# A graph attention kernel: one of the 25 gathered slots of each odd chunk comes from one-hot matmuls on an SBUF table

**Profile.** The page is one execution under the profiler, slowest core; times in us unless marked ns, Lnnn a source line. Parts: engine busy times, 40 slices in busy tenths (PEclk is TensorE's granted clock), DMA queues, the critical chain, the costliest instruction groups (busy, mean ns, idle before and its releaser), DMA issues.

```text
span 4226.6 us, 43637 instructions
## 1 busy us (share of the span) xinstructions
PE 784.0 (19%) x3577; PEld 765.8 (18%) x3577; DVE 2334.2 (55%) x3208; ACT 1297.9 (31%) x927; POOL 3162.0 (75%) x3343
## 2 busy tenths in 40 slices
PE   4202121212121212121212121111121121212110
PEld 4202121212121212121212121111121121212110
DVE  7115555556565656565656565656565555555553
ACT  3202333333232333232323232323232323233320
POOL 6777777777777777777777777777777777777757
PEclk7555555555555555555555555555555555555555
DMA  7404444444444444444444444454545454545444
GB/s 206 151 11 140 132 156 133 149 140 152 138 153 137 150 141 146 143 144 147 145 145 145 145 136 154 132 158 132 158 132 158 132 158 132 157 133 157 132 143 144
DMA packets 245762, 602.25 MB, mean 142 GB/s; under 512 B 129213, under 2 KB 153884, under 8 KB 228652
## 3 DMA queue, kind: packets, MB, share of 16 engines
q1 hardware_dynamic: 125560, 371.43, 24.6%
q0 software_dynamic: 108160, 224.91, 21.0%
q10 hardware_dynamic: 11700, 3.09, 0.4%
HBM read 361.50 MB, written 237.62 MB: 142 GB/s over the span
## 4 chain that ended last, share of the span: by engine, by line
POOL 44%; issue 23%; DMA 12%; ACTq 7%; SPq 7%; DVE 5%; PE 2%; ACT 1%; POOLq 0%; DVEq 0%
POOL rows L477 41%; DMA rows<-table,src_c 6%; DMA src_c<-in_src 5%; ACTq L677 5%; SPq L405 4%; POOL seeds L480 2%; ACTq L671 1%; POOL dump L477 1%; SPq L399 1%; PE banks L572 1%; DVE xn L840 1%; SPq L432 1%; PE banks L565 1%; DMA dump<-running,last_idx 0%; DVE top L903 0%
## 5 line engine op out<-in xcount | busy, mean ns | idle before, releaser
L477 POOL DMA_INDIRECT rows<-table,src_c x3033 | 2866.4, 945 | 931.3 <-issue 908.4
L611 PE MATMUL banks<-wscore,feat_c 128*128 128x8 f32 x3250 | 714.4, 362 | 3192.2 <-DVE banks L985 3170.5
L611 PEld LDWEIGHTS banks<-wscore,feat_c 128*128 128x128 f32 x3250 | 702.6, 331 | 3204.2 <-DVE banks L985 3013.6
L903 DVE TENSOR_TENSOR_SCAN sums<-fade_w,banks 128x3432 f32<-128x3432 f32 (+1 forms) x126 | 913.4, 7249 | 4.3
L686 ACT ACTIVATE expd<-expo 128x100 f32<-128x100 f32 (+1 forms) x126 | 36.0, 286 | 2462.5 <-DVE expo L970 2462.5
L702 ACT ACTIVATE dump<-sums 128x3300 f32<-128x3300 f32 (+1 forms) x126 | 774.0, 6143 | 0.3 <-DVE sums L903 0.3
L985 DVE TENSOR_TENSOR banks<-rows,banks 128x3300 f32<-128x3300 f32 (+2 forms) x126 | 743.7, 5903 | 0.0
L954 DVE TENSOR_TENSOR att<-att,own 128x4 f32<-128x4 f32 x92 | 15.5, 169 | 1070.9 <-DMA rows<-table,src_c 1070.9
L694 ACT ACTIVATE fade_w<-fade 128x3432 f32<-128x3432 f32 (+1 forms) x126 | 383.3, 3042 | 81.3 <-DVE fade L979 81.3
L955 DVE TENSOR_TENSOR att<-att,rows 128x100 f32<-128x100 f32 (+2 forms) x126 | 40.9, 324 | 396.7 <-DMA rows<-table,src_c 396.6
L477 POOL DMA_INDIRECT dump<-running,last_idx x98 | 99.9, 1020 | 31.7 <-issue 28.3
(11 more groups left out here) (147 smaller groups left out, 782.3 us busy)
## 6 DMA issues: line engine op xcount, KB each, us to landing
running<-dump SPq DMA_DIRECT2D x124, 1700.0 KB
feat_c<-in_feats SPq DMA_DIRECT2D x125, 832.0 KB
own<-table SPq DMA_DIRECT2D x6016, 0.5 KB
own<-table ACTq DMA_DIRECT2D x5760, 0.5 KB
rows<-table,src_c POOLq DMA_INDIRECT x3033, 2.5
rows<-in_x SPq DMA_DIRECT2D x21, 448.0 KB, 3.9
table<-tab SPq DMA_DIRECT2D x14, 462.0 KB, 5.2
out<-fade_w SPq DMA_DIRECT2D x14, 448.0 KB, 4.6
```

Of the source, the lines that this page charges most:

```text
L477: return pool.indirect_dma_start(to, None, rows_of, bass.IndirectOffsetOnAxis(ap=idx, axis=0))
L611: last = pe.matmul(banks[:, 7, SCORES + i * 2 * H:SCORES + (i + 1) * 2 * H], feat_c[:, b, i, :], wscore[:, :, :].rearrange("p a h -> p (a ...
L903: return dve.tensor_tensor_scan(dst_ap, factors, plus, 0.0, ALU.mult, combine)
```

**Starting point.**

| what | value |
|---|---|
| time, median of 3 runs | 4226.31 us (4222.46 to 4226.39) |
| profiled execution: its time, its span | 4229.0 us, 4226.6 us |
| POOL busy | 3162.0 us, 75% |
| DVE busy | 2334.2 us, 55% |
| ACT busy | 1297.9 us, 31% |
| PE busy | 784.0 us, 19% |
| granted TensorE clock, mean | 0.509 |
| DMA | 602.25 MB, mean 142 GB/s |
| chain that ended last | POOL 44%, issue 23%, DMA 12%, ACTq 7%, SPq 7%, DVE 5% |

**Task.**

```
h = relu(layernorm(x)) @ W_node.T                      # [nodes, 4, 32]
e = edge_attr @ W_edge.T                               # [edges, 4, 32]
att = leaky_relu(sum(concat(h[src], h[dst], e) * a))   # [edges, 4]
m = max(segment_max(att, dst), 0)
ex = exp(att - m[dst])
denom = segment_sum(ex, dst) + (num_edges - deg) * exp(-m)
out = x + segment_sum(ex / denom[dst] * h[src], dst)
```

**Modification.**

- Of each odd chunk from 3 to 123 (LIFTS = 61 chunks) GpSimd gathers 23 slots where it gathered 24. The row of slot 23 (LIFT) is formed on TensorE: the whole table stands in SBUF as three bf16 parts whose sum is the f32 value (`parted`, 98 columns of 128 nodes), and one-hot tiles pick the rows: 98 x 3 matmuls of a 128x128 one-hot tile by 128x132, accumulated in one PSUM bank, spread over two chunks.
- VectorE makes the one-hot tiles, in two pieces a chunk, ahead of its wait for the gathered rows; ScalarE copies the result into `rows`.
- Before the loop SyncE loads the table back into SBUF in four stages, and VectorE splits it into the three parts.
- `sums`, `fade_w` and `dump` have one buffer instead of two, which makes room in SBUF; the product and the scan of the weighted sums are done in two halves of two heads each, since the terms may use only four PSUM banks. ScalarE empties chunk t's sums right after it (before: one chunk later), between two halves of its row fetches; SyncE's store stands between the two halves of its fetches.

```diff
+ARENA = 22604
+LIFT = CHUNK - 2
+PIECES = ((0, 25), (25, 50), (50, 74), (74, 98))
+BLOCK = 13
...
+    LIFTS = (T - 3) // 2
...
+        parted = arena[:, 0:PARTED].bitcast(BF16).rearrange("p (k a w) -> p k a w", k=KT, a=3)
+        one_hot = arena[:, PARTED:ARENA].bitcast(BF16).rearrange("p (b k e) -> p b k e", b=2, e=P)
...
+        H2 = H // 2
+        terms = psum[:, 0:H2 * HW * SLOTS].rearrange("p (h w s) -> p h w s", h=H2, w=HW)
...
+        lifted_at = (banks[:, 4, 0:W], banks[:, 6, 0:W])
+        lift_spread_at = banks[:, 5, 0:P]
...
+        def has_lift(t, b):
+            return b == 1 and not (isinstance(t, int) and (t < 3 or t > 2 * LIFTS + 1))
...
+            def stage(i):
+                lo, hi, to = staged_rows[i]
+                sp.dma_start(to[:, 0:(hi - lo) * W], table_v[:, lo:hi, :].rearrange("p k w -> p (k w)")).then_inc(stage_in if i < 3 else stage_end_in, 16)
...
             def load_chunk(t, b, before, r, turn):
                 at_least(sp, terms_ready, t - 1)
+                if b == 0 and not (isinstance(t, int) and (t < 2 or t >= 2 * LIFTS - 2)):
+                    load_lift(before + 1, 1 - r // 2)
...
+            def load_fetch_store(t, b, before, r, turn):
+                load_chunk(t, b, before, r, turn)
+                fetch_half(t, 0, r, turn)
+                if not (isinstance(t, int) and t < 2):
+                    store_running(t - 2)
+                fetch_half(t, 1, r, turn)
...
             def gather_chunk(t, b, before, r, turn):
+                if isinstance(t, int) and t == 1:
+                    pool.wait_ge(carries, 1)
                 pool.wait_ge(src_in[b], 16 * (before + 1))
                 pool.sem_inc(pool_past, 1)
                 last = isinstance(t, int) and t == T - 1
-                for c in range(CUT if last else CHUNK if own_of(t, r) is None else CHUNK - 1):
+                for c in range(CUT if last else CHUNK if own_of(t, r) is None else LIFT if has_lift(t, b) else CHUNK - 1):
                     gather(rows[:, b, c, :], table, src_c[:, b, c:c + 1]).then_inc(rows_in[b], 16)
...
+            def lift_part(t, b, i, bank):
+                pe.wait_ge(hot_made, 2 * t + i + 1)
+                first, end = PIECES[2 * b + i]
+                for k in range(first, end):
+                    for a in range(3):
+                        last = pe.matmul(lifted_at[bank], one_hot[:, i, k - first, :], parted[:, k, a, :], start=(k == 0 and a == 0), stop=(k == KT - 1 and a == 2))
+                last.then_inc(hot_used, 1)
+
+            def score_and_lift(t, b, before, r, turn):
+                score_chunk(t, b, before)
+                if isinstance(t, int) and t >= 2 * LIFTS:
+                    return
+                if b == 0:
+                    pe.wait_ge(lift_in[r // 2], 16 * (turn + 1))
+                    at_least(pe, hot_made, 2 * t)
+                    pe.matmul(lift_spread_at, ones[0:1, :], lift_row[0:1, r // 2, :], start=True, stop=True).then_inc(lift_spread, 1)
+                    at_least(pe, lift_taken, before - 1)
+                for i in range(2):
+                    lift_part(t, b, i, r // 2)
...
             def widen(t, b):
                 act.wait_ge(fade_ready, t + 1)
-                at_least(act, summed, t - 1)
+                at_least(act, summed, t)
...
+            def weigh_fetch_empty(t, b, before, r, turn):
                 exps(t, b)
                 widen(t, b)
+                if b == 0 and not (isinstance(t, int) and (t < 2 or t > 2 * LIFTS)):
+                    act.wait_ge(hot_used, 2 * t)
+                    act.activation(rows[:, 1, LIFT, :], lifted_at[1 - r // 2], ACT.Copy).then_inc(lift_taken, 1)
+                fetch_half(t, 0, r, turn)
                 empty(t, b, before, r, turn)
+                fetch_half(t, 1, r, turn)
...
+            for i, (lo, hi, rows_in_k) in enumerate(staged_rows):
+                if i < 3:
+                    dve.wait_ge(stage_in, 16 * 3)
+                else:
+                    dve.wait_ge(stage_end_in, 16)
+                for first in range(lo, hi, BLOCK):
+                    end = min(first + BLOCK, hi)
+                    left = psum[:, 0:(end - first) * W].rearrange("p (k w) -> p k w", w=W)
+                    link(node_step, dve.tensor_copy(left, rows_in_k[:, (first - lo) * W:(end - lo) * W].rearrange("p (k w) -> p k w", w=W)))
+                    link(node_step, dve.tensor_copy(parted[:, first:end, 0, :], left))
+                    link(node_step, dve.tensor_tensor(left, left, parted[:, first:end, 0, :], ALU.subtract))
+                    link(node_step, dve.tensor_copy(parted[:, first:end, 1, :], left))
+                    link(node_step, dve.tensor_tensor(parted[:, first:end, 2, :], left, parted[:, first:end, 1, :], ALU.subtract))
...
                 dve.tensor_tensor(att_t, banks[:, 7, SCORES + lo * H:SCORES + hi * H].rearrange("p (c h) -> p h c", h=H), tgt_t[:, :, 1:slots], ALU.add).then_inc(added, 1)
+                if not (isinstance(t, int) and t >= 2 * LIFTS):
+                    if b == 0:
+                        dve.wait_ge(lift_spread, before + 1)
+                    for i, (first, end) in enumerate(PIECES[2 * b:2 * b + 2]):
+                        at_least(dve, hot_used, 2 * t + i - 1)
+                        dve.tensor_tensor(one_hot[:, i, 0:end - first, :], lift_spread_at[:, None, :].to_broadcast([P, end - first, P]),
+                                          node_id[:, first:end, None].to_broadcast([P, end - first, P]), ALU.is_equal).then_inc(hot_made, 1)
                 dve.wait_ge(added, t + 1)
+                if has_lift(t, b):
+                    dve.wait_ge(lift_taken, before)
...
+                for half in range(2):
+                    of = slice(half * H2, (half + 1) * H2)
+                    if half:
+                        dve.wait_ge(half_summed, t + 1)
+                    dve.tensor_copy(terms_t[:, :, :, 0], sums_old[:, of, :, old])
+                    if own_j is not None:
+                        dve.tensor_tensor(terms_t[:, :, :, n], own_h[:, of, :], share_t[:, of, g:n].to_broadcast([P, H2, HW]), ALU.mult)
+                    product = dve.tensor_tensor(terms_t[:, :, :, 1:g + 1], rows_h[:, of, :, :], share_t[:, of, None, 0:g].to_broadcast([P, H2, HW, g]), ALU.mult)
+                    if half:
+                        product.then_inc(terms_ready, 1)
+                        dve.wait_ge(terms_ready, t + 1)
+                        scan(flat4(sums_t[:, of, :, :]), flat4(wide_t[:, of, :, :]), flat4(terms_t), ALU.add).then_inc(summed, 1)
+                    else:
+                        product.then_inc(half_terms, 1)
+                        dve.wait_ge(half_terms, t + 1)
+                        dve.wait_ge(fade_wide, t + 1)
+                        at_least(dve, dump_ready, t)
+                        scan(flat4(sums_t[:, of, :, :]), flat4(wide_t[:, of, :, :]), flat4(terms_t), ALU.add).then_inc(half_summed, 1)
```

More of the change, by code:

```diff
@@ L173, in gnn_kernel @@
         own_t = sb("own_t", [OWN, P], I32)
+        lift_f = sb("lift_f", [P, LIFTS + 1])
+        lift_t = sb("lift_t", [LIFTS + 1, P])
+        lift_row = sb("lift_row", [1, 2, P])
         own = sb("own", [P, OWN_A_ROUND, W])
@@ L183, in gnn_kernel @@
         fade = sb("fade", [P, 2, H, SLOTS])
[L184 to L192, removed]
@@ L193, in gnn_kernel @@
-        zeros = blank[:, :]
+        fade_w = sb("fade_w", [P, H, HW, SLOTS])
+        sums = sb("sums", [P, H, HW, SLOTS])
+        dump = sb("dump", [P, CHUNK, RW])
+        arena = sb("arena", [P, ARENA])
+        fade_flat = fade_w[:, :, :, :].rearrange("p h w s -> p (h w s)")
+        sums_flat = sums[:, :, :, :].rearrange("p h w s -> p (h w s)")
+        dump_flat = dump[:, :, :].rearrange("p c w -> p (c w)")
+        X_HALF = KT * D // 2
+        PROBE = GROUP * PIECE
+        TAB_AT = X_HALF + PROBES * PROBE
@@ new lines, in gnn_kernel @@
+        XN_AT = TAB_AT + TABS * GROUP * RW
+        assert XN_AT + 2 * GROUP * D <= ARENA
+        x_all = [rows[:, :, :, :].rearrange("p b c w -> p (b c w)")[:, 0:X_HALF], arena[:, 0:X_HALF]]
+        probe_rows = [arena[:, X_HALF + i * PROBE:X_HALF + (i + 1) * PROBE].rearrange("p (i e) -> p i e", e=PIECE).bitcast(I32)
+                      for i in range(PROBES)]
+        tab = arena[:, TAB_AT:XN_AT].rearrange("p (i k w) -> p i k w", i=TABS, k=GROUP)
+        xn = arena[:, XN_AT:XN_AT + 2 * GROUP * D].rearrange("p (b k d) -> p b k d", b=2, k=GROUP)
@@ new lines, in gnn_kernel @@
+        ht = sums_flat[:, 0:2 * GROUP * D].rearrange("p (b d) -> p b d", b=2)
+        in_part = fade_flat[0:QP, 0:QT * P // 2].bitcast(BF16).rearrange("p (q n) -> p q n", q=QT)
+        before_column = fade_flat[0:QP, QT * P // 2:QT * (P + KT + 1) // 2].bitcast(BF16).rearrange("p (q n) -> p q n", q=QT)
+        zeros = dump_flat[:, 0:RUN * H // ZERO_PARTS]
+        signs = dump_flat[:, RUN * H // ZERO_PARTS:RUN * H // ZERO_PARTS + 2 * PIECE].rearrange("p (b e) -> p b e", b=2)
```

(97 more changed lines are left out.)

43 lines of the change are left out of this document (17 added, 26 removed).

**Outcome.** The edit saved 1.7% of the run time.

The changed kernel takes 4156.52 us (median of 4 runs, 4155.29 to 4157.36), against 4226.35 us (4 runs) for the kernel before: ratio 0.9833, interval 0.9821 to 0.9844, about 70 us less.

A forecast was written before the change was run, and what follows sets the result against it. The loop was taken to be bound by GpSimd's issue of the gathers, 1.25 us each; 4226 - 76 + 5 + 2 for the end and small waits = 4157 us, range 4138 to 4210.

The forecast's parts named there:

- 61 x 1.25 = 76 us less: GpSimd's issue path in the loop: 61 gathers removed at 1.25 us each, 76 us less.
- 7 us back for the start, the end and small waits: Outside the gather saving: 5 us added at the start, 2 us for the end and small waits.
- The added work is hidden: In the loop: added work lies off GpSimd's path while it fits the waits, VectorE's being 12.0 us a chunk.
- Their price: VectorE's one-hot comparisons: 6,272 elements a partition and chunk at 1.1 ns each, 6.9 us a chunk.
- the room left: VectorE's wait for gathered rows: about 4 us a chunk left after the added work and 0.6 us shorter period.
- the halving of product and scan: VectorE in each chunk: product and scan done in halves cost under 1 us more.
- The price of a one-hot matmul: TensorE, 147 matmuls a chunk: 105 ns each at full clock, 15 us a chunk, 31 at half.
- The way to slower: TensorE's clock stays at 0.50, needs 37 us a chunk and sets the period: about 5,000 us; slower overall 0.11.
- The clock did rise, as forecast: TensorE in the loop: clock expected to rise from 0.5, since at half clock TensorE would never rest.
- The start and the end: Table splitting, about 75 us, falls into VectorE's idle time; 5 us allowed for queued loads, 2 for end and small waits.
- ScalarE's fetches just fit: ScalarE between widening and the next exponentials: two halves of 24 fetches should just fit.

**Why the prediction was right, and where steps of it missed.**

**Main cause: GpSimd issues 61 gathers fewer, and its issue of gathers sets the period of the loop.** The forecast was 4157 us from 61 x 1.25 = 76 us less and 7 us back for the start, the end and small waits; measured were 4156.52 us against 4226.35 us. In the traces GpSimd's gathers and the idle time before them fell from 3797.7 to 3722.9 us. With the 61 gathers put back and all the added work kept, the kernel took 1.0019 of the time of before (0.9833 with the change): the gain vanished whole. With only the rearrangement (single buffers, halves, new order of dump and store) it took 1.0014, so none of the gain lies there. The total came out within 1 us of the forecast partly by luck: the start came out 6.5 us below its term, the loop and the end some 5 us above theirs.

**The added work is hidden: right.** With no comparisons and no matmuls, and the gathers still left out, the ratio was 0.9844 against 0.9833, no difference beyond the intervals. VectorE's wait for gathered rows was 12 us in a chunk before (11.6 on average); two comparisons of 3,417 ns went into it. Their price was forecast at 6.9 us a chunk from a comparison of another shape at 1.1 ns an element, and was 6.8 us. Where that step was too rosy is the room left: the forecast said about 4 us, and it was 2.8 us a chunk (171 + 184 us over 126 chunks). The term that it had wrong is the halving of product and scan, put at under 1 us a chunk. With the rearrangement alone VectorE was busy 0.33 us a chunk more and waited 1.05 us a chunk more for the scores (136.4 us where it had been 4.3), 1.4 us together: 11.6 - 0.6 - 6.8 - 1.4 = 2.8 us. That wait for the scores is not room either, because TensorE starts the scores on VectorE's own signal: it stayed at 137.7 us when work was added. With each comparison done twice the kernel took 1.094 of the time of before (4633.51 us in one run), VectorE set the period, and the excess of 470 us over the changed kernel is the 820 us of added busy time less the 355 us of room.

**The price of a one-hot matmul: missed.** The forecast took 105 ns a matmul of 132 columns at full clock and twice that at half, from 20 matmuls of 99 columns at 90 ns in a stretch with granted clock 1.00 at the very start. Measured were 58.5 ns from start to start at granted clock 1.00 and 109 ns at 0.50 (all 17,934 of the trace), 10 to 11.3 us a chunk instead of 15 to 31. The row was misread: the 20 early matmuls started every 83 ns, 0.84 ns a column, and that is the pace of the lower level (109 ns for 132 columns, 0.83 ns a column), not of the full clock (0.44). The 1.00 beside them is no measured clock. The trace of the kernel before has no record of the granted clock before 33.9 us, and the view shows 1.00 where there is none. Seven equal matmuls took as long there as at a recorded 0.50 (1.00 shown at 26.45, 0.50 at 38.24 us):

```profile
26.45 1.73 PE L565 MATMUL banks<-ident,xn 128*128 128x128 f32 x7 [10.65 <-DVE xn L840]
38.24 1.76 PE L565 MATMUL banks<-ident,xn 128*128 128x128 f32 x7 [3.56 <-DVE xn L840]
```

So the forecast's full-clock price was really a half-clock price, and both of its prices were nearly twice too high. The Trainium skill, "TensorE: Matmul & The Clock Gate", section "Back-to-back issue gap", gives about 81 ns for a sustained pair of weight load and matmul of 128 columns; that would make 147 x 81 ns = 11.9 us a chunk as an estimate. The trace shows a lower figure for 132 columns at full clock, 58.5 ns, and the measurement decides.

**The way to slower was priced wrongly with it.** It said that TensorE at half clock would need 37 us a chunk and set the period, about 5,000 us. At the measured 109 ns, 147 matmuls are 16.0 us; with 5.7 us of scores and the 3.7 us that TensorE waits for the first comparison an estimate of 25.4 us, under the period of about 30 us. No run held the clock down, but with each matmul done twice they took 19.4 us a chunk, more than these 16.0, and the kernel 4219.64 us, not 5,000. The clock did rise, as forecast, though not because TensorE never rested; it rose in bursts with rests between them: 0.50 while the scores run and at the head of each burst of one-hot matmuls, 1.00 in its second half, 0.66 over the whole kernel. The 63 us that the doubled matmuls cost came as waits of VectorE: 206 us more for the scores, where TensorE paused 6 to 8 us once in four chunks, waiting for no engine, 174 us more for ScalarE's exponentials, and 315 us less for rows. In that kernel 6.42 MB of instructions were fetched on queue q8 instead of 0.28 MB; it counts 17 fetches in the other kernels with one-hot matmuls and 3 to 5 in those without. The Trainium skill, "Runtime: NRT & Kernel Launch", section "Instruction fetch mechanics", gives TensorE an instruction memory of 2,048 instructions, filled in blocks of 16 KiB. The loop body of four chunks has 4 x (147 + 26) x 2 = 1,384 matmuls and weight loads in the changed kernel and 2,560 with the matmuls doubled. The trace agrees in that 375 more fetches moved 6.14 MB, 16.4 KB each; that the memory's size is the threshold, or that the fetches make the pauses, is not shown by a run.

**The start and the end: both terms off, their sum near.** The forecast allowed 5 us for the loading and splitting of the table and 2 us for the end and small waits. The start was 1.5 us shorter by one trace of each kernel; it did not grow, since the splitting, 74 us of VectorE from 185 to 259 us, lies in a stretch where VectorE had idled 135 us for the seeds, while GpSimd scattered them. The end was 3.9 us longer, with the last products and scans in halves and the last exponentials behind ScalarE's copy of the sums. The loop gave 73.4 us of the 76: a gather took 946 ns where it took 945, about 3 us over 2,972 of them. In all 4.7 us of the 76 came back between the profiled executions, where 7 had been allowed.

**ScalarE's fetches just fit: right.** They stand between the widening and the next exponentials in two halves of 24; VectorE's wait for the exponentials went from 40.9 to 47.6 us in the whole kernel.

**What to carry to other kernels.**

When one engine's issue rate sets the period (its idle time says "issue" and the rest wait for what it brings), count the instructions taken from it and multiply by their full spacing, busy time and issue gap together; work moved to engines that wait for that result is free up to the wait. Count as room only the wait for the bottleneck itself, here 2.8 us of 3.9 us: a wait on an engine that starts on one's own signal does not shrink when work is added. Before an instruction is cut into halves, look at what the whole one hid: here a scan of 7.3 us had hidden 5.7 us of scores. Before the clock of TensorE is made the main risk, price a matmul from start to start in a steady burst whose granted clock is on record, not from the count in a short stretch, and check whether even the half clock would reach the period.

**What the runs showed of the hardware that was not expected.**

- bf16 matmuls of 132 columns, each with its own weight load of 128 columns, start every 58.5 ns at granted clock 1.00 and every 109 ns at 0.50. That is 140 and 131 cycles of the granted clock for 132 columns, so in the steady burst the weight load costs next to nothing.
- The clock of 1.00 shown from 10 to 14 us after the start is not a record: there is none before 33.9 us in that trace. The groups of matmuls that ran before it had the pace of 0.50: the f32 ones of 136 columns started every 227 ns, as at a recorded 0.50, and not every 116 ns, as at a recorded 1.00; the bf16 ones of 99 columns every 83 ns.
- Doubling the matmuls of TensorE's loop body brought 375 more instruction fetches and, once a turn of the loop, a pause of 6 to 8 us that no semaphore explains. The kernel took 63 us more, of which these pauses are a part. Whether the fetches make the pauses is open.
